# The first aggregation of a graph kernel: sums kept in PSUM at the node tile's column, no tensor work on GpSimd

## The chip, the cores and the metric

The kernel runs on one core of a Trainium2 chip. The metric is the device time of one execution in microseconds (us), the median of several runs. The five engines of the core are called by the profile's names: PE (TensorE), DVE (VectorE), ACT (ScalarE), POOL (GpSimd) and SP (SyncE); each has its own instruction stream, and they wait for each other by semaphores. A stream's register work, semaphore waits and issuing of DMAs are carried out by the engine's sequencer, which the profile writes as SPq, ACTq and so on.

## The reference

A graph of 3125 nodes with 64 features and 100,000 edges passes four layers, each added to the node features and normalised. The changed stage is the sum of the first layer (and, with the same pass, the node degrees):

```
def _L0_gnn_ref(x, edge_index, edge_attr):
    row, col = (edge_index[0], edge_index[1])
    B = jnp.exp(-edge_attr)
    msgs = B[:, None] * x[col]
    out = jax.ops.segment_sum(msgs, row, num_segments=N_NODES)
    return out
...
x = _layernorm(x + _L0_gnn_ref(x, edge_index, edge_weight), axis=-1)
x = _layernorm(x + _L1_gnn_ref(...), axis=-1)
x = _layernorm(x + _L2_gnn_ref(...), axis=-1)
x = _layernorm(x + _L3_gnn_ref(...), axis=-1)
```

## The kernel before, in words

Stages follow one another, with a barrier of all engines between them. Setup and ranking bring the edges into an order by source node; a stage `messages` computes each edge's message and stores it to DRAM (`msg_by_src`), sorted by source node, 68 numbers an edge. Then comes the stage of this change, `aggregate` (L645 to L866), and after it the node arithmetic of the first layer, the attention layer (`attend`, called twice, for the second and third layer) and the last layer.

`aggregate` walks over 416 cells. A cell is one group of 256 consecutive edges together with one tile of 128 nodes. Four cells (eight half groups of 128 edges) make a step; there are 104 steps, and eight buffers (slots 0 to 7) that a step's data go round in. The code of 8 steps is written out once ahead of the loop (i = 0) and once as the body of a loop of 12 turns. Every wait is on a semaphore of the slot (`arrived[s]`, `left_made[s]` and so on), so within a turn one number, i or i + 1, serves all eight steps.

A step J goes through these hands:

- SP issues three of the four loads of `rows` (L704, `load_groups`), ACT the fourth, four steps ahead. The address of each is read from a row of indices in SBUF (`TENSOR_LOAD k_row_src`, L166, called through `several`). Before a load SP waits until the slot's last user, step J - 8, has been read (`left_made`, `located`, `ends_taken`).
- POOL, when the data have arrived, subtracts the cell's first node from each edge's node: `loc_h`, 8 numbers a partition (L743).
- ACT copies the edges' end points aside (`ends_src`, L778) and casts the messages to bf16: the high part (L787).
- DVE compares `loc_h` with the lane numbers: `hot`, a 0/1 matrix of 128 edges by 128 nodes for each half group (L832). It subtracts the high part from the message: `left` (L838).
- ACT casts `left` to bf16: the middle part (L792). POOL subtracts that: the low part (`low`, L734). The three parts together hold the message's full precision.
- PE multiplies: for each cell six matmuls of 128 x 65 (two half groups, three parts) into a place of `part_sum` in PSUM of its own (L863), 24 in a step.
- DVE adds each cell's sum to `accs` in SBUF, at the node tile's place, one of four copies (`add`, L820), four adds in a step, five steps behind. The node tile comes from `TENSOR_LOAD n_row_src`.

At the end DVE adds the four copies (L845 to L847). At the start DVE clears them (L798), and every engine first counts up the slot semaphores that it will be waited on for (L708 to L712 on SP: 24 increments).

## Time and profile before

| | |
|---|---|
| median of 3 runs | 6139.15 us (6130.17 to 6145.74) |
| the profiled execution | 6115.67 us, of which the span of its instructions 6113.9 us |
| PE busy, share of the span | 2651.2 us, 43% |
| DVE busy | 2660.4 us, 44% |
| POOL busy | 2617.4 us, 43% |
| ACT busy | 648.7 us, 11% |
| `aggregate` in the span | from 1561.1 us to 1852.7 us |
| mean granted clock of PE | 0.577 of full speed |

The shares are means over all stages, so they do not say what bounds any one of them. "Busy" leaves out what the sequencers do: register work, waits and the issuing of DMAs. SP has no row there at all, since it does nothing else. All times in the rows below are counted from the start of the span.

### The profile page before, as it was taken

What the parts mean: (1) busy time and instruction counts of PE and PEld (TensorE: products, weight loads), DVE (VectorE), ACT (ScalarE), POOL (GpSimd) and SP (SyncE); (2) the same over time, 40 slices, a digit from 0 to 9 for tenths busy, and PEclk for the clock granted to TensorE, in tenths of its full rate; (3) what the DMA queues carried; (4) which work ended last, traced back from release to release, by engine and by line L of the source; (5) the groups of instructions that cost most, each with busy time, mean ns of one, the idle gap of its engine ahead of it and who ended that gap; (6) DMA issues with size and microseconds to landing.
All of it is one profiled execution on the core that took longest, in us unless ns stands there. A gap on an engine that the chain in (4) does not pass through costs nothing. (4 is left out here: it accounts for less than half of the span.)

```text
span 6113.9 us, 76298 instructions
## 1 busy us (share of the span) xinstructions
PE 2651.2 (43%) x19111; PEld 1824.4 (30%) x19112; DVE 2660.4 (44%) x5319; ACT 648.7 (11%) x1473; POOL 2617.4 (43%) x2730
## 2 busy tenths in 40 slices
PE   0133233322462244444444444355545445545498
PEld 0033223322452223333333333233323222333233
DVE  8511111111785344444544445355445555554500
ACT  0011111110340000011101011001001000010100
POOL 0076666666451445454444541344444444444100
PEclk9755555555555555555555555565555555555599
DMA  0133333332451333333333331222222222222355
GB/s 17 60 122 118 105 112 116 114 105 78 84 106 25 99 87 95 89 89 95 94 86 89 93 90 37 52 74 67 67 65 68 71 65 69 63 68 67 98 212 204
DMA packets 532995, 537.42 MB, mean 88 GB/s; under 512 B 213791, under 2 KB 370325, under 8 KB 532619
## 3 DMA queue, kind: packets, MB, share of 16 engines
q1 hardware_dynamic: 243738, 289.81, 15.9%
q0 software_dynamic: 81072, 115.82, 8.8%
q10 hardware_dynamic: 208000, 130.01, 7.0%
q14 instruction: 152, 1.24, 0.1%
q8 instruction: 33, 0.54, 0.0%
HBM read 377.41 MB, written 159.59 MB: 88 GB/s over the span
## 5 line engine op out<-in xcount | busy, mean ns | idle before, releaser
L1381 POOL DMA_INDIRECT rows<-nodes_xl,id_slot x832 | 822.8, 989 | 1152.1 <-ACT id_slot L1398 513.9
L1381 POOL DMA_INDIRECT rows<-nodes_kv,id_slot x832 | 809.3, 973 | 980.8 <-ACT id_slot L1398 390.3
L638 POOL DMA_INDIRECT msg_by_src<-message,place_slot x832 | 820.8, 986 | 478.8 <-issue 268.5
L1700 PE MATMUL counts_p<-hot_blocks 128*128 128x128 bf16 x2080 | 551.3, 412 | 659.6 <-DVE running_counts L1569 504.1
L599 PE MATMUL picked<-X,hotT 128*128 x1664 | 368.9, 423 | 831.4 <-DVE hotT L578 697.3
L1569 DVE SCALAR_TENSOR_TENSOR running_counts<-running_counts,same_block,counts_p 128x128 f32<-128x128 f32 x1040 | 360.5, 347 | 726.0 <-remote 528.0
L599 PEld LDWEIGHTS picked<-X,hotT 128*128 128x128 f32 x1664 | 359.1, 332 | 841.3 <-issue 841.3
L1700 PEld LDWEIGHTS counts_p<-hot_blocks 128*128 128x128 bf16 x2080 | 276.8, 148 | 870.4 <-DVE running_counts L1569 508.0
L1741 PE MATMUL sums<-parts,hot 128*128 128x68 bf16 (+1 forms) x4992 | 346.5, 251 | 371.1 <-DVE parts L1558 274.5
L560 DVE TENSOR_TENSOR message<-picked,w_dst 128x512 f32<-128x512 f32 x104 | 71.7, 689 | 983.1 <-remote 644.4
L1741 PEld LDWEIGHTS sums<-parts,hot 128*128 128x128 bf16 x4992 | 320.3, 167 | 421.7 <-issue 421.7
L1676 PE MATMUL picked<-q_parts,hotT 128*128 x2496 | 219.9, 233 | 354.8 <-issue 308.5
L1592 DVE TENSOR_TENSOR hot_blocks<-lane_b,block_loc 128x1024 bf16<-128x1024 bf16 (+1 forms) x416 | 324.4, 822 | 81.3 <-issue 64.0
L1676 PEld LDWEIGHTS picked<-q_parts,hotT 128*128 128x128 bf16 x2496 | 160.8, 116 | 423.9 <-issue 413.4
L1422 ACT CAST parts<-mixed 128x544 bf16<-128x544 f32 (+1 forms) x208 | 130.0, 638 | 1259.4 <-DVE mixed L1549 670.1
L863 PE MATMUL part_sum<-parts,hot 128*128 128x65 bf16 x2496 | 172.1, 250 | 132.8 <-POOL parts L734 132.8
L1542 DVE TENSOR_TENSOR mixed<-rows,turn_p 128x544 f32<-128x544 f32 x104 | 72.6, 720 | 349.0 <-remote 343.5
L1671 PE MATMUL picked<-rows,ident 128*128 128x512 f32 x208 | 201.1, 1068 | 47.5 <-DMA rows<-nodes_xl,id_slot 46.3
L1676 PEld LDWEIGHTS picked<-xr_parts,hotT 128*128 128x128 bf16 x2496 | 147.4, 124 | 247.0 <-issue 246.8
L1676 PE MATMUL picked<-xr_parts,hotT 128*128 x2496 | 167.2, 230 | 120.6 <-issue 120.5
L863 PEld LDWEIGHTS part_sum<-parts,hot 128*128 128x128 bf16 x2496 | 160.9, 168 | 145.4 <-issue 145.4
L611 ACT CAST place_slot<-place_dst 128x8 int32 (+1 forms) x104 | 20.5, 197 | 1248.5 <-issue 623.9
(348 smaller groups left out, 3778.7 us busy)
## 6 DMA issues: line engine op xcount, KB each, us to landing
adjacency<-running_counts ACTq DMA_DIRECT2D x1040, 64.0 KB
loc_all<-loc_by_cell SPq DMA_DIRECT2D x104, 512.0 KB
hotT<-hotT_by_step SPq DMA_DIRECT2D x208, 256.0 KB
hot<-hot_by_step SPq DMA_DIRECT2D x208, 256.0 KB, 2.8
blocks<-adjacency SPq DMA_DIRECT2D x40, 1280.0 KB
hot_by_step<-hot ACTq DMA_DIRECT2D x104, 256.0 KB
hotT_by_step<-hotT ACTq DMA_DIRECT2D x104, 256.0 KB
rows<-msg_by_src SPq DMA_DIRECT2D x312, 68.0 KB
```

The costliest lines, as they stand in the source:

```text
L599: ins = nc.tensor.matmul(picked[:, s, 2 * q + g, :], hotT[:, s, 2 * q + g, :], X[:, bass.ds(n, 1), :].rearrange("p a c -> p (a c)"), start ...
L638: pool.indirect_dma_start(out=msg_dram, out_offset=bass.IndirectOffsetOnAxis(ap=ids[:, s, t:t + 1], axis=0), in_=rows[:, s, t, :], in_offs ...
L863: ins = nc.tensor.matmul(part_sum[:, s, b, 0:cols], hot[:, s, :, t], parts[:, s, m % 3, t, :], start=m == 0, stop=m == 5)
L1381: pool.indirect_dma_start(out=rows[:, j, t, :], out_offset=None, in_=table, in_offset=bass.IndirectOffsetOnAxis(ap=ids[:, j, t:t + 1], axis=0)
L1422: nc.scalar.copy(parts[:, q % 2, 0, :, :], mixed[:, q % 2, :, :]).then_inc(high_made, 1)
L1542: v.tensor_tensor(mixed[:, q % 2, :, :].rearrange("p t (h k) -> p (t h) k", h=H), rows[:, slot, :, value_at:value_at + cols].rearrange("p ...
L1569: v.scalar_tensor_tensor(runs[:, r, q, :], before_it, same[:, bass.ds(J * BBODY + (count_from + q), 1)], counts_p[:, q - HALVES[half][0], ...
L1592: v.tensor_tensor(hot_b[:, j % 2, q, :, :], lane_b[:], block_loc[:, q, bass.ds(J * BT + 2 * count_from, BT)].unsqueeze(1).to_broadcast([P, ...
L1671: nc.tensor.matmul(picked[:, j % 2, :, :], ident[:], rows[:, j, :, 0:D], start=True, stop=False)
L1676: ins = nc.tensor.matmul(picked[:, j % 2, t, :], hotT[:, j % 4, t, :], near[:, m, bass.ds(n, D)], start=ef and m == 0, stop=m == 2 and (ef ...
L1700: ins = nc.tensor.matmul(counts_p[:, q - HALVES[half][0], :], hot_b[:, r, 1, :, t], hot_b[:, r, 0, :, t], start=g == 0, stop=g == 1)
L1741: ins = nc.tensor.matmul(sums[:, bass.ds(n, cols)], hot[:, p * 4 + q, :, t], parts[:, q % 2, m, t, :], start=False, stop=False)
```

## The change: what it does

`aggregate` is written anew for its one caller.

- `sums`, four banks of PSUM, is zeroed by four matmuls with a zero operand and then holds the sums of all 25 node tiles for the whole stage: a node tile n has the columns from 72 n + 8 (n // 7) on. Each of the 24 matmuls of a step adds there (`start=False`), at a column that PE reads from `n2_row_src`. The adds of DVE (L820), `accs`, its clearing and its final adds go. At the end four matmuls close the banks and DVE copies them out in four pieces.
- The columns are worked out at the start by nine DVE operations on one partition, the same that `window_links` does for the other order at L501 to L508.
- POOL has no part any more. `loc_h` and the low part go to DVE.
- DVE's step is now: `loc_h` of J, `left` of J - 1, `hot` of J, low part of J - 2. ACT's middle part comes one step behind (before: two).
- The semaphores count steps over the whole stage, one for all slots (only `arrived` stays one a slot). The increments at the start go, and the number to wait for is another one in each step.

```
-                accs = sbuf("accs", [P, BODY, NT, cols], ctx=c)
-                part_sum = psum("part_sum", [P, RS, BODY, P], c)
...
+                sums = psum("sums", [P, 4 * 512], c)
...
+                def known(J, below):
+                    return isinstance(J, int) and J < below
+
+                def load(eng, engine, i, s, cells):
+                    J = i * RS + s
+                    if not known(J, RS):
+                        eng.wait_ge(left_made, J - (RS - 1))
+                        eng.wait_ge(ends_taken, J - (RS - 1))
+                        eng.wait_ge(located, J - (RS - 1))
                     groups = msg_dram.rearrange("(k g p) r -> p (k g) r", g=2, p=P)
+                    ks = several(k_row["src"][0:1, bass.ds(J * BODY + cells[0], len(cells))], engine, GROUPS)
                     for q, k in zip(cells, ks):
                         eng.dma_start(rows[:, s, 2 * q:2 * q + 2, :], groups[:, bass.ds(k * 2, 2), :]).then_inc(arrived[s], 16)
...
-                @block.gpsimd
-                def _(pool):
...
-                        nc.gpsimd.tensor_tensor(parts[:, r, 2, :, :], left[:, r, :, :], parts[:, r, 1, :, :],
-                                                ALU.subtract).then_inc(low_made[r], 1)
...
                 @block.vector
+                    clear(v.memset(nothing[:], 0.0))
+                    dve.sem_inc(opened, 1)
+                    clear(v.tensor_copy(lane_h[:], lane[:].unsqueeze(2).to_broadcast([P, P, TB])))
+                    clear(v.tensor_copy(n_c[:], n_row["src"][:, BODY:]))
...
+                    clear(v.tensor_copy(n2_src[:], n_c[:]))
+                    dve.sem_inc(opened, 1)
...
+                    def step(i, s):
+                        J = i * RS + s
+                        if not (isinstance(i, int) and i == LOOPS):
+                            dve.wait_ge(arrived[s], i * (16 * BODY) + 16 * BODY)
+                            cells = n_all[:, bass.ds(J * BODY, BODY)].unsqueeze(2).to_broadcast([P, BODY, 2])
+                            v.tensor_tensor(loc_h[:, s, :].rearrange("p (b g) -> p b g", g=2),
+                                            rows[:, s, :, D + 1].rearrange("p (b g) -> p b g", g=2), cells,
+                                            ALU.subtract).then_inc(located, 1)
+                        if not known(J, 1) and not (isinstance(i, int) and i == LOOPS and s > 0):
+                            r = (s - 1) % RS
+                            dve.wait_ge(high_made, J)
+                            v.tensor_tensor(left[:, r, :, :], rows[:, r, :, 0:cols], parts[:, r, 0, :, :], ALU.subtract).then_inc(left_made, 1)
+                        if not (isinstance(i, int) and i == LOOPS):
+                            dve.wait_ge(located, J + 1)
+                            if not known(J, RS):
+                                dve.wait_ge(summed, J - (RS - 1))
+                            v.tensor_tensor(hot[:, s, :, :], lane_h[:], loc_h[:, s, :].unsqueeze(1).to_broadcast([P, P, TB]),
+                                            ALU.is_equal).then_inc(hot_made, 1)
+                        if not known(J, 2):
+                            r = (s - 2) % RS
+                            dve.wait_ge(middle_made, J - 1)
+                            v.tensor_tensor(parts[:, r, 2, :, :], left[:, r, :, :], parts[:, r, 1, :, :], ALU.subtract).then_inc(low_made, 1)
+                    run(dve, step, 2)
+                    dve.wait_ge(closed, 1)
+                    for b in range(4):
+                        m = min(7, NT - 7 * b)
+                        clear(v.tensor_copy(acc[:, 7 * b:7 * b + m, 0:cols],
+                                            sums[:, b * 512:b * 512 + m * 72].rearrange("p (k c) -> p k c", c=72)[:, :, 0:cols]))
...
                 @block.tensor
+                        ns = several(n2_src[0:1, bass.ds(J * BODY, BODY)], EngineType.PE, N2_BOUND)
+                        pe.wait_ge(hot_made, J + 1)
+                        pe.wait_ge(low_made, J + 1)
+                        for b, n in enumerate(ns):
+                            for t in (2 * b, 2 * b + 1):
+                                for m in range(3):
+                                    ins = nc.tensor.matmul(sums[:, bass.ds(n, cols)], hot[:, s, :, t], parts[:, s, m, t, :],
+                                                           start=False, stop=False)
+                        ins.then_inc(summed, 1)
```

SP's stream at the second step of the loop body, before (ISA is a piece of register work, with the wait in it; the three DMAs are the step's three loads):

```order
L166 ISA
L166 TENSOR_LOAD k_row_src
L704 ISA
L704 DMA rows<-msg_by_src 128x2x68
L704 ISA
L704 DMA rows<-msg_by_src 128x2x68
L704 ISA
L704 DMA rows<-msg_by_src 128x2x68
```

And the same step of the changed kernel:

```order
L686 REGISTER_ALU
L166 ISA
L166 TENSOR_LOAD k_row_src
L692 ISA
L692 DMA rows<-msg_by_src 128x2x68
L692 ISA
L692 DMA rows<-msg_by_src 128x2x68
L692 ISA
L692 DMA rows<-msg_by_src 128x2x68
```

One register instruction is added, which works out the step's number; it stands in the second to the eighth step of the loop body, so 7 times in each of 12 turns. All else on SP is as it was.

DVE's stream at the second step of the loop body, before (`hot`, `left`, and the four adds to `accs` with what they read):

```order
L832 TENSOR_TENSOR hot<-lane_hot,loc_h 128x1024
L838 TENSOR_TENSOR left<-rows,parts_1 128x520
L166 ISA
L166 TENSOR_LOAD n_row_src
L820 ISA
L820 TENSOR_TENSOR accs<-accs,part_sum 128x65
L820 ISA
L820 TENSOR_TENSOR accs<-accs,part_sum 128x65
```

And after (`loc_h` and the low part have come from POOL):

```order
L742 ISA
L742 TENSOR_TENSOR loc_h<-rows,n_all 128x8
L748 TENSOR_TENSOR left<-rows,parts_1 128x520
L750 REGISTER_ALU
L752 REGISTER_ALU
L753 TENSOR_TENSOR hot<-lane_hot,loc_h 128x1024
L758 TENSOR_TENSOR parts_1<-left,parts_1 128x520
```

The adds are gone from DVE's step, two subtractions have come in, and `hot` stands behind `left` of the step before.

## Rows read from the trace of the kernel before

**Rows 1.** Busy us (instructions) by engine in the stage; PE clock, DMA share, GB/s

```profile
1561.00:1853.00 292.00, 172.14 (x2496) 160.94 (x2496) 252.71 (x629) 133.56 (x312) 148.61 (x208) 0.51 0.54 100
```

**Rows 2.** Groups of instructions: busy us, mean ns; idle before, and by whom

```profile
L832 DVE TENSOR_TENSOR hot<-lane_hot,loc_h 128x1024 bf16<-128x1024 bf16 x104 | 120.3, 1157 | 33.2 <-DVE accs L820 18.0 <-POOL loc_h L743 15.2
L838 DVE TENSOR_TENSOR left<-rows,parts 128x520 f32<-128x520 f32 x104 | 73.4, 705 | 1.1 <-ACT parts L787 0.7 <-DVE accs L820 0.4
L820 DVE TENSOR_TENSOR accs<-accs,part_sum 128x65 f32 x416 | 63.1, 209 | 2.8 <-DVE accs L820 2.8
L734 POOL TENSOR_TENSOR parts<-left,parts 128x520 bf16<-128x520 f32 x104 | 124.6, 1199 | 3.8 <-ACT parts L792 3.8
...
L743 POOL TENSOR_TENSOR loc_h<-rows,n_all 128x8 bf16<-128x8 f32 x104 | 28.2, 271 | 166.8 <-DMA rows<-msg_by_src 166.7
```

**Rows 3.** Timeline about one arrival in the middle: start, us, engine, idle before

```profile
1702.32 0.22 ACT L778 COPY ends_src<-rows 128x16 f32 x1 [1.14 <-DMA rows<-msg_by_src]
1702.38 0.55 POOL L743 TENSOR_TENSOR loc_h<-rows,n_all 128x8 bf16<-128x8 f32 x1 [0.67 <-DMA rows<-msg_by_src]
```

**Rows 4.** Timeline of SP, three windows: the first 24 loads, the middle, 24 there

```profile
1563.69 19.30 SPq L704 DMA_DIRECT2D rows<-msg_by_src  x24
...
1600.26 231.78 SPq L704 DMA_DIRECT2D rows<-msg_by_src  x268
...
1699.69 20.60 SPq L704 DMA_DIRECT2D rows<-msg_by_src  x24
```

**Rows 5.** Line L704 (loads): ns min/median/max, first and last start us

```profile
L704 SPq DMA_DIRECT2D rows<-msg_by_src x312: 372/373/997, 1563.7 to 1832.8; - x156
```

**Rows 6.** Line L166 in the stage: index reads and register work of SP

```profile
L166 SPq TENSOR_LOAD <-k_row_src x104: 665/670/881, 1562.6 to 1830.8; - x104
...
L166 SPq FUSED_REGOPS  x96: 60/60/72, 1583.2 to 1830.7; - x96
```

**Rows 7.** Line L686 (the loop's end and head) on SP

```profile
L686 SPq FUSED_REGOPS  x12: 41/41/41, 1583.1 to 1812.7; - x12
...
L686 SPq ALU_OP  x12: 37/37/37, 1604.4 to 1833.2; - x12
L686 SPq COMPARE_BRANCH  x12: 40/45/59, 1604.4 to 1833.3; - x12
```

**Rows 8.** Line L710: one of three lines of SP's increments at the start

```profile
L710 SPq EVENT_SEMAPHORE  x8: 17/17/17, 1561.1 to 1562.4; - x8
```

**Rows 9.** Timeline behind the last arrival: the stage's end

```profile
1834.87 0.22 ACT L778 COPY ends_src<-rows 128x16 f32<-128x16 f32 x1 [1.11 <-DMA rows<-msg_by_src]
...
1843.16 1.65 PE L863 MATMUL part_sum<-parts,hot 128*128 128x65 bf16 x24 [0.83 <-POOL parts L734]
...
1846.29 0.64 DVE L820 TENSOR_TENSOR accs<-accs,part_sum 128x65 f32 x4 [0.70 <-DVE accs L820]
...
1850.86 1.85 DVE L847 TENSOR_TENSOR acc<-accs 128x1625 f32<-128x1625 f32 x1
```

**Rows 10.** Lines L832 and L567: the same comparison in this stage and in `messages`

```profile
L832 DVE TENSOR_TENSOR hot<-lane_hot,loc_h x104: 678/1113/1672, 1572.3 to 1835.9; 128x1024 bf16<-128x1024 bf16 x104
...
L567 DVE TENSOR_TENSOR hot<-lane_h,loc x104: 671/681/686, 299.5 to 1485.7; 128x1024 bf16<-128x1024 bf16 x104
```

**Rows 11.** Line L1558: the low part on DVE, in the attention layers

```profile
L1558 DVE TENSOR_TENSOR parts<-left,parts x208: 700/713/726, 2126.1 to 5745.4; 128x544 bf16<-128x544 f32 x52, 128x528 bf16<-128x528 f32 x52
```

**Rows 12.** Group of a DVE operation on 8 numbers a partition

```profile
L2044 DVE TENSOR_TENSOR scores<-scores,rows 128x8 f32<-128x8 f32 x104 | 18.7, 180 | 5.0 <-issue 1.4
```

**Rows 13.** Timeline: first and last of nine column operations in `window_links`

```profile
288.78 0.36 DVE L501 CAST n_cell<-n_row_dst 1x416 f32<-1x416 int32 x1
...
292.62 0.36 DVE L508 CAST n_row<-n_cell 1x416 int32<-1x416 f32 x1
```

**Rows 14.** Timeline: two scatters of 24 matmuls in the attention layers

```profile
5722.31 3.12 PE L1741 MATMUL sums<-parts,hot 128*128 128x66 bf16 x48 [0.66 <-DVE parts L1558]
```

**Rows 15.** Line L326: a DVE copy out of PSUM

```profile
L326 DVE COPY n_all<-n_all x2: 593/593/593, 188.3 to 1539.9; 128x416 f32<-128x416 f32 x2
```

More of the change, by code:

```diff
@@ L843, in _ @@
-                    run(dve, step, 5)
-                    last = serial(dve, own, 4 if cols > D + n_extra and not by_group else 2 if by_group else 3)
-                    last(nc.vector.tensor_tensor(accs[:, 0, :, :], accs[:, 0, :, :], accs[:, 1, :, :], ALU.add))
-                    last(nc.vector.tensor_tensor(accs[:, 2, :, :], accs[:, 2, :, :], accs[:, 3, :, :], ALU.add))
-                    last(nc.vector.tensor_tensor(acc[:, :, 0:cols], accs[:, 0, :, :], accs[:, 2, :, :], ALU.add))
+                    clear(v.memset(nothing[:], 0.0))
@@ L854, in step @@
+                    for b in range(4):
+                        nc.tensor.matmul(sums[:, b * 512:(b + 1) * 512], nothing[:, 0:P], nothing[:], start=True, stop=False)
+                    pe.wait_ge(opened, 2)
                     def step(i, s):
[L855 to L859 removed]
@@ L860, in step @@
[L860 to L865 removed]
+                        J = i * RS + s
+                        ns = several(n2_src[0:1, bass.ds(J * BODY, BODY)], EngineType.PE, N2_BOUND)
@@ L866, in _ @@
                     run(pe, step)
+                    for b in range(4):
+                        ins = nc.tensor.matmul(sums[:, b * 512:b * 512 + 1], nothing[:, 0:P], nothing[:, 0:1], start=False, stop=True)
+                    ins.then_inc(closed, 1)
         def block_staircase():
```

187 lines of the change are left out of this document (38 added, 149 removed).

## The prediction

> **What bounds the stage now.** I read first the busy times by engine in the stage [rows 1]. It lasts 292 us, 4.8% of the span; DVE is busy for 253 us of it (87%), PE for 172, POOL for 149, ACT for 134. The reader is to see that DVE looks like the limit, with 13% missing. Next the groups of instructions [rows 2]: DVE's step is `hot` 1157 ns, `left` 705 and four adds of 209, 2.70 us with small overlaps, and `hot` waits 33.2 us in all. By this view alone the change, which takes 416 adds from DVE, is worth a lot. But POOL's `loc_h` waits 166.7 us, all of it for the loads of `rows`. So the data are late, and the question is why.
>
> The timeline about one arrival [rows 3] shows ACT and POOL, both idle, starting within 0.06 us of each other on the same data: they are let go by the arrival. If the loads were issued well ahead, the data would lie there. The timeline of SP, which issues three loads of four [rows 4], tells why they are not. In its first 24 loads, three for each of the first eight steps, SP has no buffer to wait for: these take 19.30 us. In the middle of the stage 24 loads take 20.60 us, and 268 loads take 231.78 us, 2.59 us for a step's three. SP is as slow with nothing to wait for as it is in the loop. The sum of its own instructions says the same: three DMA issues of 373 ns [rows 5], one index read of 670 and register work of 60 [rows 6], and register moves and gaps between them. From the first index read at 1562.6 to the last load at 1832.8 it is 270.2 us for 104 steps, 2.60 us each. SP's instruction stream sets the pace of this stage; DVE, at most 252.71 / 104 = 2.43 us busy in a step [rows 1], is just quick enough to follow, which is why both look full.
>
> On this a rule of the Trainium skill speaks against me: the page "DMA: Bandwidth & Descriptors", section "Issuing engines are not separate DMA queues", holds the issue time on the sequencer to be usually small beside the DMA itself. By that rule SP could run ahead and the stage would fall to DVE's pace (the first rival); by the timeline of SP [rows 4] it cannot. The rows decide here, since SP's first 24 loads have nothing else to wait for.
>
> **The change part by part.**
>
> SP's loads: the same three issues, the same index read, the same register work with its wait in 104 steps. Added is one register instruction in 7 of 8 steps of 12 turns, 84 in all. Its own time is bounded below by 37 ns, the register instruction of the loop's end [rows 7]. Above: in the loop 24 loads take 20.60 - 19.30 = 1.30 us longer than the first 24 [rows 4], for 8 pieces of register work of 60 ns and the loop's 37, 45 and 41 ns [rows 6, 7], 11 instructions; 1.30 / 11 = 0.118 us each with its gap. The difference also holds a branch, so I take the middle, 0.08: 84 x 0.08 = +6.7 us (3.1 to 9.9). All of it is on the path, since nothing covers SP.
>
> SP's start: the 24 increments ahead of its first index read go, from 1561.1 to 1562.6 [rows 6, 8]: -1.5 us (0 if another engine is late with its own start).
>
> DVE's step: the four adds go (4 x 209 = 0.84 us), `hot` falls from 1157 to 680 ns, and `loc_h` and the low part come. That `hot` falls I take from one line's two views [rows 10]: in this stage its shortest is 678, its median 1113, while in `messages`, where POOL does only DMA work, all 104 are between 671 and 686. The Trainium skill names a cause, page "SBUF — State Buffer", section "Who interferes with whom": a DVE instruction with two SBUF inputs contends with a GpSimd instruction that reads SBUF; the rows agree. The low part takes 713 on DVE [rows 11], `loc_h` is bounded by 180 from below [rows 12] and 271, POOL's time for it [rows 2], from above. New step: 180 + 705 + 680 + 713 = 2.28 us, with 271 2.37. That is under SP's 2.60 + 0.08 = 2.68. So what DVE has left in a step, 0.3 to 0.4 us, is idle time in front of `loc_h`: the lighter step is worth nothing. Behind that new wait for the arrival three more operations of DVE's queue stand, and PE behind them; but they take 2.3 us and the next arrival is 2.68 away.
>
> ACT: the same three casts and copies and the same load; its register instruction and its new wait on DVE's `left` in the same step are hidden, ACT being busy for 134 us of 292 [rows 1]. If that cover went, its fourth load would be late; it is issued four steps, some 10 us, ahead.
>
> PE: the same 24 matmuls. With columns from a register two scatters of 24 take 3.12 us in the attention layers, index reads included [rows 14], so 1.56 a step against 172.1 / 104 = 1.66 now [rows 1]: no cost, and far under 2.68. The granted clock in the stage is 0.51, the lower of the two levels (1.2 GHz); should it rise, PE would only wait longer.
>
> DVE's start: nine column operations of 288.78 to 292.98, 4.2 us [rows 13], and some more, in place of clearing `accs`. Costs nothing: SP has to issue the first step's loads meanwhile, and DVE is faster than SP after it. Without that cover it would be 4.2 us.
>
> The stage's end: from the last arrival at 1834.87 to the end of the last add, 1850.86 + 1.85 = 1852.71, it is 17.84 us [rows 9]: to 1846.93 the last steps' low parts, matmuls and adds to `accs` trail behind, 12.1 us, and then come three long adds of 1.85. After: behind the last arrival DVE runs `loc_h`, `left`, `hot`, low, `left`, low, low, 0.18 + 0.70 + 0.68 + 0.71 + 0.70 + 0.71 + 0.71 = 4.4 us (ACT's last middle part lies beside a low part), PE 1.65, four closing matmuls and a handover some 0.3, four copies out of PSUM of about 0.59 [rows 15] 2.4, and some ten handovers of 0.1: 9.8 us. So -8.0 us (-9 without the handovers; -5 with 0.4 for each).
>
> Sum: +6.7 - 1.5 - 8.0 = -2.8 us (from 3.1 - 1.5 - 9 = -7.4 to 9.9 - 0 - 5 = +4.9). The profiled execution took 6115.67 us, so it would take 6112.9; it lies 23.5 us under the median of the runs shown, 6139.15, so this is measured from the median: 6136.
>
> **The rivals.**
>
> DVE is the limit after all, and SP merely keeps step with it. Then the stage falls from 2.60 to 2.28 us a step, 104 x 0.32 = -33 us, and with start and end 6139 - 33 - 9.5 = 6096. For it: DVE is 87% busy, and `hot` waits on DVE's own adds more than on POOL [rows 2]. Against: SP's rate is the same with nothing to wait for [rows 4].
>
> DVE becomes the limit, slower than SP: `hot` keeps its 1157 ns, since what makes it long is not POOL's reading but something that stays, and with its place behind `loc_h` it pays the wait on DVE's own result that it pays now on the adds, 18.0 us in all [rows 2] or some 0.2 us a step. Then a step is 0.27 + 0.70 + 1.16 + 0.71 + 0.2 = 3.04 us, 104 x 0.44 = +46, with start and end 6139 + 46 - 9.5 = 6176. For it: DVE takes over all of POOL's work. Against: 671 to 686 in 104 of 104 where POOL reads no SBUF for arithmetic [rows 10]. It decides from a DVE step of 2.68 us on, that is from a `hot` of 1.0 us with everything else as priced.
>
> PE is held up by reading columns (24 matmuls broken by four register moves, all adding into the same banks). Over 2.68 us a step it would show; the row of the attention layers gives 1.56 [rows 14]. At 3 us a step it would be 104 x 0.4 = +42, 6171. I give it next to nothing.
>
> **How the numbers follow.** About 0.3%, 18 us, is what a measurement of this kernel can tell from no change; the runs of before alone spread over 15.6 us. The forecast, SP's pace stays: 0.85. DVE freed, 6096: 0.07. DVE the limit, 6176: 0.05. PE or something outside the stage: 0.03. The forecast's own range is 6132 to 6144 by the bounds of the sum, and with half the spread of the runs on either side, 8 us, 6124 to 6152; I let it go a little lower for the first rival: 6120 to 6152. Faster by over 0.3% then has 0.07 and some 0.02 of the forecast's own scatter, 0.09; slower 0.05, 0.03 of the rest less what is faster there, 0.07 in all with the scatter; within 0.3% is 0.84.
>
> **What would show it.** In the profile after: SP's 24 loads in the loop take some 21.2 us, more than the 20.60 of before; the stage from SP's first index read to its last load stays within 270 to 281 us; DVE's `hot` is at 0.68 us in all 104 steps, and DVE waits for the arrival in nearly each step, 0.3 us or more, with POOL empty; the tail behind the last arrival is about 10 us. Wrong it is if SP's loads come closer together than 2.5 us a step, or if DVE stands without idle time and SP begins to wait; and if the three loads' issue is unchanged but the whole moves by more than 18 us, then something outside the stage has moved.

## The result: 1.15% slower, with the stage itself as forecast

| | before | after |
|---|---|---|
| median beside each other, 8 runs each | 6130.34 us (6116.26 to 6145.74) | 6200.69 us (6197.71 to 6207.36) |
| ratio, 95% interval | | 1.0115 (1.0103 to 1.0127) |
| profiled execution: span | 6113.9 us | 6208.7 us |
| `aggregate`, barrier to barrier | 292.7 us | 290.9 us |
| first attention stage, barrier to barrier | 1770.7 us | 1845.7 us |
| second attention stage, barrier to barrier | 1870.4 us | 1891.6 us |

The prediction was 6136 us (6120 to 6152), no change. The changed stage did what it said; the loss is in a stage whose code was not touched. First the stage. Busy times by engine after (us, busy us and instructions of PE, PEld, DVE, ACT, POOL, then clock, DMA share, GB/s), the answer to [rows 1]:

```profile
1561.00:1851.00 290.00, 175.87 (x2504) 161.10 (x2504) 214.10 (x431) 143.16 (x312) 0.00 (x0) 0.50 0.54 100
```

DVE's groups there (busy us, mean ns, idle before and by whom), the answer to [rows 2, 10, 11 and 12]:

```profile
L758 DVE TENSOR_TENSOR parts<-left,parts 128x520 bf16<-128x520 f32 x104 | 72.2, 694 | 0.1
L748 DVE TENSOR_TENSOR left<-rows,parts 128x520 f32<-128x520 f32 x104 | 72.1, 694 | 0.0
L753 DVE TENSOR_TENSOR hot<-lane_hot,loc_h 128x1024 bf16<-128x1024 bf16 x104 | 71.2, 685 | 0.0
L742 DVE TENSOR_TENSOR loc_h<-rows,n_all 128x8 bf16<-128x8 f32 x104 | 17.5, 168 | 72.1 <-DMA rows<-msg_by_src 72.0
```

POOL is empty, `hot` has fallen from 1157 to 685 ns, and all of DVE's idle time, 72 us, now stands before `loc_h`, put down to the loads. SP's loads in the timeline (start, us), and its index reads and loads by line (ns min/median/max, first and last start), the answer to [rows 4, 5 and 6]:

```profile
1600.88 230.56 SPq L692 DMA_DIRECT2D rows<-msg_by_src  x258
```

```profile
L166 SPq TENSOR_LOAD <-k_row_src x104: 665/671/878, 1560.9 to 1836.9; - x104
...
L692 SPq DMA_DIRECT2D rows<-msg_by_src x312: 372/373/796, 1562.0 to 1838.9; - x156
```

258 loads, 86 steps, in 230.56 us are 2.68 us a step, against 2.60 before. From the first index read to the last load it is 278.0 us. The end of the stage in the timeline, the answer to [rows 9]:

```profile
1841.42 0.22 ACT L710 COPY ends_src<-rows 128x16 f32<-128x16 f32 x1 [1.21 <-DMA rows<-msg_by_src]
...
1843.76 4.58 PE L781 MATMUL sums<-parts,hot 128*128 128x65 bf16 x72 [1.03 <-DVE parts L758]
...
1848.46 2.44 DVE L763 COPY acc<-sums 128x455 f32<-128x455 f32 x4 [2.93 <-PE sums L786]
```

From the last arrival to the end of the last copy it is 9.5 us; before it was 17.84.

Now the first attention stage, in windows over the whole of it, of before and of after:

```profile
2006.00:3777.00 1771.00, 792.05 (x6786) 568.41 (x6786) 842.43 (x1682) 177.22 (x394) 809.28 (x832) 0.55 0.34 89
```

```profile
2005.00:3851.00 1846.00, 786.02 (x6786) 564.78 (x6786) 841.31 (x1682) 177.27 (x394) 796.90 (x832) 0.55 0.33 85
```

The same instructions, nearly the same busy times, the same clock, and 75 us more: a wait. It is found by groups. Two of DVE's groups in this stage, of before:

```profile
L1592 DVE TENSOR_TENSOR hot_blocks<-lane_b,block_loc 128x1024 bf16<-128x1024 bf16 x208 | 134.4, 688 | 40.6 <-issue 29.2 <-DVE running_counts L1569 2.1
...
L1469 DVE TENSOR_SCALAR held<-turn_p,be_col,lt_col 128x128 f32<-128x128 f32 x26 | 10.7, 410 | 177.7 <-remote 140.2 <-issue 24.3 <-PE turn_p L1708 13.3
```

And of after:

```profile
L1513 DVE TENSOR_TENSOR hot_blocks<-lane_b,block_loc 128x1024 bf16<-128x1024 bf16 x208 | 134.4, 688 | 11.0
...
L1390 DVE TENSOR_SCALAR held<-turn_p,be_col,lt_col 128x128 f32<-128x128 f32 x26 | 10.7, 410 | 299.9 <-remote 269.9 <-issue 18.1 <-PE turn_p L1629 11.9
```

`held` takes the maxima of a window's scores, behind TensorE's turning of them (`turn_p`). It waits 122 us more, while `hot_blocks`, the first operation behind DVE's loop branch, waits 30 us less. The trace of before shows what `hot_blocks` waited for: DVE had to fetch instructions there. The queue of instruction fetches (packets, MB, share), of before and of after:

```profile
q14 instruction: 152, 1.24, 0.1%
```

```profile
q14 instruction: 93, 0.76, 0.0%
```

One turn of the loop after, in the timeline:

```profile
2442.43 0.94 POOL L1302 DMA_INDIRECT rows<-nodes_kv,id_slot  x1 [12.64 <-ACT id_slot L1319]
...
2442.64 2.29 DVE L1453 TENSOR_TENSOR total<-total,sums 128x2048 f32<-128x2048 f32 x1 [0.33 <-PE sums L1576]
2443.68 0.94 POOL L1302 DMA_INDIRECT rows<-nodes_kv,id_slot  x1 [0.30 <-issue]
...
2448.05 0.48 PE L1629 MATMUL turn_p<-scaled_ident,scores 128*128 128x128 f32 x2
...
2461.19 0.94 POOL L1302 DMA_INDIRECT rows<-nodes_kv,id_slot  x1 [0.30 <-issue]
2465.20 0.41 DVE L1390 TENSOR_SCALAR held<-turn_p,be_col,lt_col 128x128 f32<-128x128 f32 x1 [20.27 <-remote]
```

GpSimd issues 16 gathers back to back, 2442.4 to 2462.1. TensorE's last matmul for the window has its row at 2448; DVE goes on at 2465.2, 3 us behind the last gather. In between nothing runs but the gathers. In after this gap is 20.3 to 20.4 us in each of 11 turns; in before it is between 4.6 and 18.0 us, at 18.0 in three turns. A turn of before with a short one:

```profile
2425.99 1.29 DVE L1592 TENSOR_TENSOR hot_blocks<-lane_b,block_loc 128x1024 bf16<-128x1024 bf16 x2 [2.71 <-issue]
...
2436.43 0.41 DVE L1469 TENSOR_SCALAR held<-turn_p,be_col,lt_col 128x128 f32<-128x128 f32 x1 [5.31 <-remote]
```

So two questions were put to the chip: what in the change moves an untouched loop, and what the gap is. The second attention stage's 21 us are not explained here: in the first four kernels below this stage took 1881.8 to 1898.7 us, and it does not follow what was done to them (1898.7 in the one that takes the loss away).

### The profile page after: what moved, and what is told of

It reads as the page before. It is cut to its first block and busy times, and to the rows that moved or that the text cites. A ratio compares the mean times of both kernels' runs of the same rounds, so it can differ in the third digit from the quotient of the medians.

```text
span 6208.7 us, 75279 instructions
## 1 busy us (share of the span) xinstructions
PE 2648.0 (43%) x19119; PEld 1821.9 (29%) x19120; DVE 2618.3 (42%) x5121; ACT 658.2 (11%) x1473; POOL 2459.3 (40%) x2522
## 5 line engine op out<-in xcount | busy, mean ns | idle before, releaser
L1662 PEld LDWEIGHTS sums<-parts,hot 128*128 128x128 bf16 x4992 | 321.3, 167 | 443.6 <-issue 443.5
L1463 DVE TENSOR_TENSOR mixed<-rows,turn_p 128x544 f32<-128x544 f32 x104 | 72.6, 719 | 353.9 <-remote 338.5
L781 PE MATMUL sums<-parts,hot 128*128 128x65 bf16 x2496 | 173.9, 251 | 111.1 <-DVE parts L758 111.0
L781 PEld LDWEIGHTS sums<-parts,hot 128*128 128x128 bf16 x2496 | 160.5, 168 | 125.3 <-issue 125.3
L611 ACT CAST place_slot<-place_dst 128x8 int32 (+1 forms) x104 | 20.5, 197 | 1228.1 <-issue 633.5
```

The lines of the kernel that those rows point to most:

```text
L781: ins = nc.tensor.matmul(sums[:, bass.ds(n, cols)], hot[:, s, :, t], parts[:, s, m, t, :], start=False, stop=False)
L1463: v.tensor_tensor(mixed[:, q % 2, :, :].rearrange("p t (h k) -> p (t h) k", h=H), rows[:, slot, :, value_at:value_at + cols].rearrange("p ...
L1662: ins = nc.tensor.matmul(sums[:, bass.ds(n, cols)], hot[:, p * 4 + q, :, t], parts[:, q % 2, m, t, :], start=False, stop=False)
```

## The experiments

Each ratio is against the kernel before on the same chip and in the same hours; on the chip of the first result before took 6130 us, on that of the next four kernels 6154, on the others 6246 to 6258. The absolute times in the expectations are meant for the first chip; across chips only ratios can be set side by side. "Attention 1" is the first attention stage of the profiled run. In the expectations D is the theory that TensorE's signals are seen late by every engine alike, P its narrowing to the ends of matmuls; H, that DVE's lateness is the remedy by itself, and I, that it is the fetch or something else; L, that the change is worth nothing once the gathers are held back; N, that SP's issue paces `aggregate`.

### Does the length of the instruction streams do it?

Counted in the two programs, the change makes the streams ahead of the attention stage shorter by 172 instructions on DVE, 85 on POOL, 40 on ACT, 26 on SP, and longer by 86 on PE. What stands behind them is the same, in another place. Four kernels put increments of a semaphore that nobody waits for ahead of the attention stage, and change nothing else:

```
+    for _ in range(172):          # DVE, in the store ahead of the stage
+        dve.sem_inc(spare, 1)
```

`a_dve` is after with DVE's 172; `a_rest` is after with the other engines' (26, 40, 85, and 170 on PE), and none on DVE; `a_all` is after with all of these. `b_all` is before with 84 on DVE (after has 172 fewer there, this 84 more: 256 apart), 230 on SP, 216 on ACT, 171 on POOL, 86 on PE.

`a_all`: 

> The changed kernel, with increments of spare semaphores that nobody waits for, put between the changed stage and the first attention stage on every engine (26 on SyncE, 172 on VectorE, 40 on ScalarE, 85 on GpSimd, 170 on TensorE), so that the code of both attention loops stands in each engine's instruction stream where it stood in the kernel before (TensorE: the same place but 256 instructions on). Theory A (the loss comes from where the unchanged attention code stands in the streams): the first attention stage goes back from 1845.7 us to about 1771, the second from 1891.6 to about 1870, and the whole to 6100 to 6135 us. Theory B (the loss comes from what the changed stage leaves behind, in memory, queues or GpSimd): the stages stay at 1846 and 1892 and the whole at about 6200. Theory C (a fixed loss of the phase between engines as they enter the loop, set by the first few windows): any value between, and the jumps of 8 to 10 us in each turn still there or gone together.

`a_dve`: 

> As the kernel with increments on every engine, but on VectorE alone (172), so that only VectorE's attention code stands where it stood before. Theory A, with VectorE as the engine: first attention stage about 1771 us, whole 6100 to 6135. Theory A, with another engine: 1846 and about 6200. Theory B: 1846 and about 6200.

`a_rest`: 

> The counterpart: increments on SyncE (26), ScalarE (40), GpSimd (85) and TensorE (170), none on VectorE, whose attention code stays where the change put it. Theory A, with VectorE as the engine: 1846 us and about 6200 for the whole. Theory A, with another engine: about 1771 and 6100 to 6135. Theory B: 1846 and about 6200.

`b_all`: 

> The kernel before, with such increments on every engine (230 on SyncE, 84 on VectorE, 216 on ScalarE, 171 on GpSimd, 86 on TensorE), so that the attention code stands where it stands in the changed kernel, or 256 instructions on. The summing stage is the old one. Theory A: first attention stage from 1770.7 us to about 1846, second from 1870.4 to about 1892, whole about 6220. Theory B: 1771, 1870 and about 6130.

| | ratio (95%) | attention 1 | fetch packets |
|---|---|---|---|
| `a_all` | 1.0042 (1.0020 to 1.0064) | 1812.2 us | 151 |
| `a_dve` | 1.0008 (0.9986 to 1.0029) | 1817.8 us | 150 |
| `a_rest` | 1.0109 (1.0075 to 1.0142) | 1844.4 us | 94 |
| `b_all` | 1.0090 (1.0056 to 1.0124) | 1850.9 us | 101 |

The group of `held` in this stage, of `a_dve` and of `a_rest`:

```profile
L1390 DVE TENSOR_SCALAR held<-turn_p,be_col,lt_col 128x128 f32<-128x128 f32 x26 | 10.7, 410 | 238.7 <-remote 207.3 <-PE turn_p L1629 28.7 <-issue 2.7
```

```profile
L1390 DVE TENSOR_SCALAR held<-turn_p,be_col,lt_col 128x128 f32<-128x128 f32 x26 | 10.7, 410 | 297.8 <-remote 267.1 <-PE turn_p L1629 25.9 <-issue 4.7
```

DVE's place alone takes the loss away; the other engines' places do nothing for it; and the kernel before becomes as slow as after by increments that do no work. `a_all` ought to have come out at 1.00 as well; it kept 0.4%. Its fetches are back and its gaps are mixed, but it lies 19 us above `a_dve` (6179.9 against 6161.1), and where these are was not found.

Later, on another chip, `b_dve` put the 84 on DVE alone into the kernel before, and `a_dve16` only 16 on DVE into after:

`b_dve`: 

> The kernel before, with 84 spare increments on VectorE alone ahead of the first attention stage, so that only VectorE's attention code stands where the change puts it (256 instructions on). Theory A, with VectorE as the engine: no wait of 3 us behind the branch of its first loop, a gap of 20 us behind the addition of the sums in every turn, ratio 1.008 to 1.014. If the other engines' code matters: ratio 0.998 to 1.004.

`a_dve16`: 

> The changed kernel with only 16 spare increments on VectorE ahead of the first attention stage (the kernel that shares the loads with GpSimd happened to move VectorE's code by 16 and showed the 3 us behind the branch again). Theory A: 3 us behind the branch in each turn, gaps of 5 to 18 us instead of 20.2 in all, first attention stage 15 to 40 us shorter than in the changed kernel, ratio 0.998 to 1.006. If the place matters in another way (the full 172 are needed): ratio 1.009 to 1.014.

`b_dve`: 1.0051 (1.0034 to 1.0069), a loss, but less than the 1.008 to 1.014 expected; after itself comes to 1.0032 on such a chip (see `after_again`). Attention 1 is 1871.9 us. The group of `held`:

```profile
L1469 DVE TENSOR_SCALAR held<-turn_p,be_col,lt_col 128x128 f32<-128x128 f32 x26 | 10.6, 409 | 317.0 <-remote 306.5 <-PE turn_p L1708 10.5
```

Its gap is 20.5 us in all turns and its fetches are 96: DVE alone suffices in this direction too, and a place 256 instructions further on acts like that of after. `a_dve16`: 1.0012 (0.9992 to 1.0031), the wait behind the branch is back and the fetches are 149, but the gaps stand mostly at 18.2 us, and its profiled run, the slowest of its ten, has attention 1 at 1870.0. A shift of 16 instructions is enough to bring the fetch back, and with it not all turns are relieved. That is also the most that these runs say on why the loss differs by chip; before was not traced on the other chips.

Page "Runtime: NRT & Kernel Launch" of the Trainium skill, section "Instruction fetch mechanics", says that prefetch is sequential, and that a taken branch whose target is not in the small window held at that moment costs a fetch before execution goes on. The 2.7 us before `hot_blocks` and the packets agree. By that rule the kernel without the fetch should be the faster one; the runs show the reverse, since another wait takes its place.

### What is the gap?

Four kernels, from after, with the attention stage touched at one place. `a_seen` lets ACT wait for the same three signals of TensorE (`products`, `biased`, `turned`) as a witness. `a_slow` makes DVE late by an idle copy of about 3 us just ahead of the sum's addition (`total`), behind `hot_blocks` and the scores of that turn. `a_swap` puts the sum's addition of 2.3 us behind `held`. `a_hold` lets GpSimd wait for the turned scores before its 16 gathers:

```
+    if ef and j in (2,):                       # a_hold, ahead of the gathers
+        pool.wait_ge(turned, i * 2 + j // 4)
...
+    if ef and j == 0:                          # a_slow
+        v.tensor_copy(idle[:], lane[:].unsqueeze(1).to_broadcast([P, 21, P]))
```

`a_seen`: 

> The changed kernel, with ScalarE as a witness in the first attention stage: once per loop turn, in a place where it would wait for VectorE anyway, it waits for the three signals of TensorE that SyncE and VectorE wait for there (products, biased, turned) and marks each with an increment of a semaphore that nobody waits for. In the changed kernel's trace TensorE's rows end 1.9, 3.9 and 6.1 us after the first of 16 gathers in a row, SyncE goes on 7.1 and 19.8 us after it and VectorE 22.7 us after it. Theory D (TensorE's work or its signals really come late; the ends of its rows are only modelled): ScalarE sees them 5 to 7, about 20 and about 22 us after the first gather, as SyncE and VectorE do. Theory E (the signals come in time, and SyncE and VectorE themselves stand still): ScalarE sees all three within 7 us. The time stays at that of the changed kernel in both, about 6200 us, first attention stage about 1846.

`a_hold`: 

> The changed kernel, but in the first attention stage GpSimd starts the run of 16 gathers that falls on the loop's turn only when TensorE has turned the scores of the window before (about 6 us later than now). Theory F (the 20.2 us that VectorE stands still per turn come from the 16 gathers that run meanwhile): VectorE's gap behind the addition of the sums falls from 20.2 us to under 6 in each turn; the stage is shortened by 11 turns of 16 us, less up to 6 us each that the gathers are later: 1846 to between 1670 and 1790 us, the whole 6025 to 6145. Theory G (the gathers are not the cause): the gap stays at 15 to 20 us, the gathers come later, and the stage takes 1846 to 1920 us, the whole 6200 to 6280.

`a_slow`: 

> The changed kernel, with one idle copy of 128 by 2688 elements (some 3 us) on VectorE at the head of each turn of the first attention loop, so that VectorE comes to the sums as late as in the kernel before, without the instruction fetch that delays it there. Theory H (what helps in the kernel before is that VectorE comes 3 us later): the gap behind the addition of the sums is 20.2 us in some turns and 3 to 14 in others, the stage 1770 to 1820 us, the whole 6120 to 6175. Theory I (what helps is the fetch itself, or anything else that differs): the gap stays at 17 to 18 us in all turns, the stage at 1846 to 1880, the whole at 6200 to 6235.

`a_swap`: 

> The changed kernel, but at the loop's turn VectorE takes the window's maxima before it adds the sums of the window before (it then waits for the turned scores first, without the 2.3 us addition ahead). Theory D (the signal itself comes about 22 us after the first gather): VectorE waits some 22 us in one piece and adds the sums behind it; the stage stays at 1846 or gets up to 30 us longer (2.3 us in each of 11 turns), the whole 6200 to 6230. Theory J (the addition, a read of four banks of PSUM, is what holds up TensorE beside it): the wait falls under 8 us, the stage to 1700 to 1800 us, the whole 6050 to 6155.

| | ratio (95%) | attention 1 | gap before `held` |
|---|---|---|---|
| `a_seen` | one run, 6276.9 us | 1871.9 us | as after |
| `a_hold` | 0.9949 (0.9923 to 0.9974) | 1820.0 us | 3.6 to 5.3 us |
| `a_slow` | 1.0050 (1.0032 to 1.0067) | 1868.2 us | 17.9 to 18.0 us in all turns |
| `a_swap` | 1.0100 (1.0080 to 1.0121) | 1895.8 us | 23.1 to 23.2 us in all turns; idle 348.5 us over the stage, 299.9 in after |

In `a_seen`, in a turn whose gathers run from 2455.3 to 2475.0, TensorE's last rows of the three groups end at 2457.2, 2459.2 and 2462.1. ACT sees the first signal at 2464.0, as SP does, the second at 2478.15 and the third at 2478.29; DVE goes on at 2478.30. So the signal is late for all who wait, not DVE for the signal. `a_slow` shows that DVE's lateness at the sum is no remedy: with DVE 3 us later the gap is 2.4 us shorter, and it stays in every turn. (The fetch of before stands ahead of `hot_blocks` and the scores; lateness there was not tried.) `a_swap` shows that DVE's addition is not its cause: without it ahead, the wait is 2.8 us longer, which is about the addition itself, and the stage is the longest of all. `a_hold` takes the gap away by taking away what it lies beside. The groups of `held` and of `carry_col` in it, and that of `carry_col` in `a_seen`, which ran on the same chip:

```profile
L1392 DVE TENSOR_SCALAR held<-turn_p,be_col,lt_col 128x128 f32<-128x128 f32 x26 | 10.7, 410 | 113.5 <-PE turn_p L1631 58.1 <-remote 53.1 <-issue 2.3
...
L1429 DVE COPY carry_col<-turn_p 128x6 f32<-128x6 f32 x26 | 4.3, 165 | 196.4 <-remote 167.9 <-PE turn_p L1645 28.6
```

```profile
L1435 DVE COPY carry_col<-turn_p 128x6 f32<-128x6 f32 x26 | 4.3, 165 | 48.4 <-PE turn_p L1651 44.4 <-remote 4.0
```

The fetches of `a_hold` are 93, as in after: no fetch is needed for the remedy. But most of the wait moves. `carry_col` takes a later result of TensorE, and the held gathers now run beside that one: against `a_seen`, `held` waits 198 us less, `carry_col` 148 us more, and the stage is 52 us shorter, 1820.0 us. That is less than the 56 to 176 us off after's 1846 that theory F had forecast. It also shows once more what the wait hangs on: it goes where the gathers go.

Is every signal late while the gathers run, or only those at the end of a matmul? `a_two_signals` lets TensorE's sequencer send a mark of its own behind the issue of each of the three groups, and lets ACT pass a mark on to DVE:

```
+    pe.sem_inc(sent_on, 1)       # PE's sequencer, not tied to a matmul
+    act.wait_ge(products, i * 8 + 1); act.sem_inc(seen, 1); act.sem_inc(ping, 1)
+    dve.wait_ge(ping, i); dve.sem_inc(noted, 1)
```

`a_two_signals`: 

> The changed kernel with witnesses in the first attention loop, once per turn: TensorE's sequencer increments a semaphore of its own behind the issue of each of the three groups (picked products, bias, turned scores), beside the signal that the last matmul of the group gives when it ends; ScalarE waits for each pair in order and marks it, and when it has seen the products it pings VectorE, which marks the ping before it waits for the turned scores. Theory P (TensorE's array or the end of its matmuls is late, the signals between engines are not): ScalarE sees the first sequencer mark within 3 us of the first gather, the products' signal 7 us after it, later marks long before the later signals, and VectorE notes the ping within 0.2 us of its sending. Theory Q (every signal between engines is held while the gathers run): the sequencer's marks come as late as the matmuls' signals, and the ping is noted only some 3 us behind the last gather. The time stays at that of the changed kernel, ratio 1.00 to 1.015.

One run: 6263.93 us, attention 1 1860.6 us. The marks of one turn by line (last numbers: when), whose gathers run from 2447.7 to 2467.4; in order TensorE's first mark sent, seen by ACT; `products` seen by ACT; its mark noted by DVE; TensorE's third mark sent; `biased` and `turned` seen by ACT:

```profile
L1694 PEldq EVENT_SEMAPHORE  x1: 51/51/51, 2449.3 to 2449.3; - x1
L1354 ACTq EVENT_SEMAPHORE  x1: 17/17/17, 2449.6 to 2449.6; - x1
L1356 ACTq EVENT_SEMAPHORE  x1: 17/17/17, 2458.5 to 2458.5; - x1
L1545 DVEq EVENT_SEMAPHORE  x1: 21/21/21, 2458.6 to 2458.6; - x1
L1705 PEldq EVENT_SEMAPHORE  x1: 51/51/51, 2453.6 to 2453.6; - x1
L1361 ACTq EVENT_SEMAPHORE  x1: 17/17/17, 2470.5 to 2470.5; - x1
L1365 ACTq EVENT_SEMAPHORE  x1: 17/17/17, 2470.7 to 2470.7; - x1
```

And the matmuls' rows in the timeline of that turn:

```profile
2447.87 1.74 PE L1615 MATMUL picked<-q_parts,hotT 128*128 x24
...
2449.68 2.05 PE L1626 MATMUL turn_p<-ef_slot,wide_we 128*128 128x128 f32 x16
```

The marks of the sequencers that another engine stood waiting for arrive at once, 0.3 us from TensorE to ACT (the first) and 0.1 from ACT to DVE, in the middle of the gathers. The signals tied to ends of matmuls come 9 us (`products`: 2449.6 to 2458.5) and 19 us (`biased`: 2451.7 to 2470.5) behind the matmuls' rows, the latter 3 us behind the last gather. So what is late is the end of TensorE's work, or the report of it, and not signals in general. The ends in the rows are modelled, so these marks alone do not tell whether TensorE itself was held up or only its report was late.

The starts of its rows tell more, at another place of the same turn of after, where 16 gathers run from 2484.8 to 2504.8:

```profile
2487.15 2.95 PE L1662 MATMUL sums<-parts,hot 128*128 128x68 bf16 x45 [3.31 <-DVE parts L1479]
2490.53 0.26 PE L1662 MATMUL sums<-parts,hot 128*128 128x68 bf16 x1 [0.43 <-issue]
2491.93 0.22 PE L1662 MATMUL sums<-parts,hot 128*128 128x68 bf16 x1 [1.13 <-issue]
2493.34 0.22 PE L1662 MATMUL sums<-parts,hot 128*128 128x68 bf16 x1 [1.20 <-issue]
...
2507.47 0.55 PE L1597 MATMUL picked<-q_parts,hotT 128*128 x7 [0.50 <-issue]
```

```profile
2507.66 0.72 DVE L1463 TENSOR_TENSOR mixed<-rows,turn_p 128x544 f32<-128x544 f32 x1 [10.59 <-remote]
```

45 matmuls start within 2.95 us; then, from 5 us behind the first gather to 3 us behind the last, they start singly or a few at a time, 0.4 to 1.2 us of idle time apart, with nothing in the profile that they wait for. DVE's `mixed`, which waits for the 48 matmuls of `sums`, goes on 14 us behind the last of their rows. Over the stage `mixed` stands idle for 349.0 us in before and 353.9 in after: a wait of the same kind, larger than the one that the change made worse, at a place that no run here touched. So here TensorE itself goes slowly beside the gathers, and not only its report is late. What slows it stays open.

GpSimd's rows tell what the fetch changes at the turn. The turn of before with the short gap of 5.31 us, and one with a long gap:

```profile
2426.14 1.36 POOL L1381 DMA_INDIRECT rows<-nodes_kv,id_slot  x1 [11.96 <-ACT id_slot L1398]
...
2427.80 0.95 POOL L1381 DMA_INDIRECT rows<-nodes_kv,id_slot  x1 [0.30 <-issue]
```

```profile
2556.13 1.21 POOL L1381 DMA_INDIRECT rows<-nodes_kv,id_slot  x1 [11.25 <-ACT id_slot L1398]
...
2557.65 0.95 POOL L1381 DMA_INDIRECT rows<-nodes_kv,id_slot  x1 [0.31 <-issue]
...
2578.94 0.41 DVE L1469 TENSOR_SCALAR held<-turn_p,be_col,lt_col 128x128 f32<-128x128 f32 x1 [17.97 <-remote]
```

Without a fetch the first gather takes 0.94 us and the second starts 1.25 us behind it, as in after. With one, a packet of the fetch begins while the first gather runs, and that gather takes longer. In the 55 turns with a fetch in five profiles (before, `a_all`, `a_dve`, `a_dve16`, `a_share`) the gap follows the start of the second gather: up to 1.55 us behind the first the gap is 18.0 to 18.4 us (23 turns), from 1.65 us on it is 4.6 to 9.6 (12 turns), and in between 7.5 to 18.2. In the middle of each turn of after the second gather starts 2.06 us behind the first; the 16 gathers run beside the same groups of matmuls there, and `held` waits only 2.4 to 4.9 us. So gathers beside the matmuls are not enough for the gap, and the fetch seems to relieve a turn by holding back GpSimd for some tenths of a us, not by making DVE late. This is read from the rows; no run paused GpSimd behind its first gather alone.

### What is the change worth without the gap, and what does SP's pace cost?

With the gathers held in both attention stages: `b_hold` is before, `a_hold2` after. `a_share` is after with one of SP's three loads in `aggregate` issued by GpSimd, which the change has left idle; `a_share_hold` has both edits.

```
-    run(sp, lambda i, s: load(sp, EngineType.SP, i, s, range(BODY - 1)))
+    run(sp, lambda i, s: load(sp, EngineType.SP, i, s, range(BODY - 2)))
...
+    run(pool, lambda i, s: load(pool, EngineType.Pool, i, s, [BODY - 2], arrived_pool))
```

`b_hold`: 

> The kernel before, with the old summing stage, but GpSimd starts the 16 gathers at the loop's turn only behind TensorE's turned scores, in both attention stages. Theory F (gathers that run while TensorE signals at the turn hold those signals up; the kernel before pays it in part, in gaps of 4.5 to 18 us): VectorE's gap behind the addition of the sums is 3 to 6 us in every turn, and the kernel is 20 to 90 us faster than the kernel before (ratio 0.985 to 0.997). Theory K (holding the gathers helps only where VectorE's loop needs no fetch): ratio 1.00 to 1.01.

`a_hold2`: 

> The changed kernel with the same hold, in both attention stages (a_hold had it in the first alone, ratio 0.9949). If the change itself is worth what the forecast said once the gathers no longer fall on the turn (theory L): within 10 us of the kernel before with the same hold, on either side. If the changed code costs the attention stages something else too (theory M): 50 to 70 us slower than that one. The hold in the second stage: its gaps of 5 to 14 us go to 3 to 6, the stage 10 to 50 us shorter; or nothing there, ratio 0.995.

`a_share`: 

> The changed kernel, with one of SyncE's three loads of each step of the summing stage issued by GpSimd instead, which has no other work there (with semaphores of its own). Theory N (SyncE's issue, 2.60 us for one index read and three loads, sets the pace of the stage): SyncE's step falls by one load of 0.57 us and one index of about 0.19, to some 1.85 us; VectorE's 2.24 us of work per step or ScalarE's step is then the limit, and the stage falls from 291 us to between 250 and 280. Theory O (the loads' landing or VectorE's chain sets it): the stage stays at 286 to 295. The attention stages stay as long as in the changed kernel.

`a_share_hold`: 

> Both: GpSimd's share of the loads in the summing stage, and the gathers at the turns held in both attention stages. By theories N and F the two gains add up: 10 to 40 us faster than the changed kernel with the hold alone, ratio 0.98 to 0.993 to the kernel before. By theory O no faster than with the hold alone.

| | ratio (95%) | `aggregate` | attention 1 | attention 2 |
|---|---|---|---|---|
| `b_hold` | 0.9921 (0.9894 to 0.9949) | 292.3 us | 1815.4 us | 1910.6 us |
| `a_hold2` | 0.9942 (0.9924 to 0.9961) | 291.3 us | 1822.9 us | 1913.9 us |
| `a_share` | 0.9895 (0.9854 to 0.9936) | 213.6 us | 1868.5 us | 1928.4 us |
| `a_share_hold` | 0.9815 (0.9774 to 0.9855) | 211.9 us | 1836.8 us | 1906.7 us |

With the hold, the intervals of the kernels before and after overlap, and their medians lie 7 us (0.1%) apart, with before the faster: taken by itself, the change is worth nothing that can be told, as forecast. In `b_hold` the fetch is still there (152 packets) and costs nothing: its 2.3 to 2.5 us and the gap of 1.2 us in most turns are together as long as the gap of 3.6 us in most turns of `a_hold2`. With one load taken off SP the stage falls by 78 us, to 213.6, where 250 to 280 had been expected. The same 50 us in the middle of it (columns as above), of `a_hold2` and of `a_share`:

```profile
1650.00:1700.00 50.00, 31.08 (x447) 28.60 (x445) 36.92 (x76) 25.37 (x57) 0.00 (x0) 0.50 0.57 104
```

```profile
1650.00:1700.00 50.00, 43.78 (x631) 40.38 (x629) 49.84 (x105) 33.82 (x79) 18.74 (x26) 0.53 0.74 146
```

DVE is busy for 49.84 of 50 us instead of 36.92: now it is the limit, and more gets done in the same time. The gain is larger than the step of 2.28 us had let expect, since DVE's four operations, 2.24 us by their means in after, overlap: 213.6 / 104 = 2.05 us a step, the stage's start and end included.

Page "DMA: Bandwidth & Descriptors" of the Trainium skill, section "Issuing engines are not separate DMA queues", holds that spreading DMAs over engines saves only the sequencer's time, usually small beside the DMA. Here the sequencer's time was the whole pace, and the measurement decides: 78 us of 291.

At last the two ends on one chip: after once more, and the kernel with both edits.

`after_again`: 

> The changed kernel itself once more, beside the kernel before on one chip. Its ratio was 1.0115; single looks at it with witnesses gave 1.003 on two other chips, on which the kernel before took 6246 and 6258 us instead of 6130. Theory A says that the changed kernel pays the 20 us gap in every turn on any chip, and the kernel before as often as its fetch fails to save it: ratio 1.008 to 1.014 on a chip where the kernel before takes about 6150, 1.002 to 1.007 where it takes about 6250.

`a_share_hold_again`: 

> The fastest kernel so far (GpSimd's share of the loads in the summing stage, gathers at the turn held in both attention stages) beside the changed kernel on one chip. Expected from the first runs: 0.978 to 0.988 of the kernel before, 80 to 130 us faster than the changed kernel.

`after_again`: 6268.88 us, 1.0032 (1.0022 to 1.0041), gap 20.4 to 20.6 us in all turns, fetches 93. `a_share_hold_again`: 6128.78 us, 0.9801 (0.9785 to 0.9817). So after is slower than before on both chips, by 1.15% on one and 0.32% on the other, and the kernel with both edits is 140 us faster than after and 2.0% faster than before.

## Why the prediction was wrong, point by point

- SP's pace: right. Forecast 2.68 us a step, measured 2.68; the stage 278.0 us, inside the 270 to 281 given. `a_share` confirms that SP's issue was the limit.
- SP's start: right. First index read forecast at 1561.1, measured at 1560.9.
- DVE's step: `hot` forecast at 680 ns, measured 685; `loc_h` 180, measured 168; the low part 713, measured 694. DVE waits for the arrival, as said. The sum of 2.28 us was a little too long, since the overlap of neighbours was left out; `a_share` shows at most 2.05. That had no effect on the forecast, but a kernel that is limited by DVE would have gained more than the rival in which DVE is freed was priced at.
- The stage's end: forecast 9.8 us, measured 9.5.
- The stage: forecast -2.8 us, measured -1.8.
- The step that failed is the last rival, "PE or something outside the stage", with its 0.03. It had no mechanism and no price, and the sum was then made of the stage alone. Something outside moved by 75 us in the first attention stage (and by 21 us in the second, which stays unexplained): a program that is 172 instructions shorter on DVE puts the attention loop where DVE needs no fetch at its branch, and in that loop turns without the fetch wait out GpSimd's 16 gathers, each of them. That the place of DVE's code does it and that the wait hangs on the gathers is shown by runs; that the fetch helps by delaying the second gather is read from the rows; why gathers slow TensorE is open. The trace of before had shown both signs: the 2.7 us behind the branch in the attention loop, and gaps before `held` that stood at 18.0 us in some turns and at 5 in others, with nothing else between. I had read the stage of the change only. A gap that varies from turn to turn for the same code is a place that anything can move, and would have been a reason for a wider range.
- What was said to show this did: the three loads' issue is unchanged, the whole moved by 70 us, and the cause is outside the stage.

## What to carry to other kernels

When a change removes or adds instructions ahead of a loop, look at the untouched loops behind it for waits that differ between turns of the same code: they can be worth more than the change, and increments that nobody waits for test it in one run. Where a row of idle time ends at another engine's long burst of DMA issues, hold the burst back until what it delays has been signalled, and look where the wait goes then: here three quarters of it came back behind a later result. And where data are late, read the issuing sequencer's own timeline where it has nothing to wait for: if it is as slow there, share its DMAs with an idle engine before making the consumers faster.

## What was not expected of the hardware

- While GpSimd issued 16 gathers back to back (0.94 us each, 0.30 between them), signals tied to the ends of matmuls were seen 9 and 19 us behind the matmuls' rows, and marks of the sequencers within 0.3 us. Under such a run TensorE's own rows, 45 in 2.95 us ahead of it, came singly or a few at a time, with 0.4 to 1.2 us between, from 5 us behind the first gather to 3 us behind the last.
- A fetch of some 2.5 us at DVE's loop branch came and went with the place of the code: 150 packets with it, 93 without, and 16 instructions ahead of the loop were enough to bring it back. The loop with the fetch was the faster one; the gap was short where the second gather started 1.65 us or more behind the first, and long where it started at 1.55 or less.
- On one chip the kernels with the fetch scattered (`a_dve` 6149 to 6191 us in ten runs) and those without it hardly (`a_rest` 6214 to 6225 in four), where the gap is the same in each turn. On another the difference was small (`a_dve16` 6240 to 6269, `b_dve` 6269 to 6290).
